# Where the roots of a second context are taken, and in which bank the row sums of an attention step lie

## The chip, the cores and the metric

The kernel runs on the 8 cores of one Trainium2 chip, the same program on each, with a share of the batch of its own and no traffic between cores. The metric is the device time of the slowest core in microseconds.

## The reference

One block of cross attention and one gated feed-forward network, in float32, for a batch of 32 (each core takes 4):

```python
h = layernorm(x)                       # (32, 112, 256), no weights
lat = layernorm(h) * w_l + b_l
ctx = layernorm(ctx_1024) * w_c + b_c  # (32, 375, 256)
q, k, v = lat @ Wq, *split(ctx @ Wkv)  # 16 heads of 64
attn = clip(q @ k.T / 8, -11, 11)
out = softmax(attn) @ v                # per head
x = x + out @ Wo + bo
f = silu(x1 @ w1 * s1) * (x1 @ w2 * s2)    # x1 = layernorm(x)
f = gelu(f @ h1 * t1); f = gelu(f @ h2 * t2)
return x + f @ w3 * s3
```

The layer norms need one over the root of a variance for every row; the softmax needs the sum of the clipped exponentials of every row, by which the product with the values is divided.

## The kernel before

**Tiling.** A core has 4 batch entries (contexts). A context has 8 pairs of heads, so there are 32 pairs, and the attention runs in 8 steps t of 4 pairs: an even step holds the lower, an odd step the upper pairs of a context. Operands of the projections are split into a high and a low part, and each product is three matmuls. Everything goes through 8 PSUM banks of 512 columns. The order of all work on TensorE is a list of units, written out by hand in `users_of_group` (L121); engine programs follow it with semaphores.

**Units.** ("S", t) sums the rows: two matmuls of a block matrix with `folded_hi` and `folded_lo`. ("P", t) is the product of probabilities and values of step t. ("QK", g) are the scores of pair g, in two banks. ("V", ...) and ("K", ...) are projections of values and keys, three and four to a step, ("Q", m) queries, ("W", e) the output projection of a context, ("X", e, k) the transposes of a normalised context, ("T", e) transposes of finished rows, ("Z", 0) a small check of weights.

**Order on TensorE.** `group(t)` (L794) issues S(t-1), P(t-1), the scores of four pairs, then values, keys, and what else the step has: in step 0 queries and the transposes of context 1, in steps 2, 4 and 6 the output projection of a finished context. Step 0 has two units of keys and four of queries.

**Banks.** `banks_of` (L170) gives each unit its bank. Scores have three slots of two banks (`slot_bank`), pair g in slot g mod 3, and X, W, T and Z borrow banks of these slots. K, V, Q, S and P after the prologue take turns in the two banks of a ring (`RING`, L161). Before a unit is written, TensorE waits until the unit that was in that bank before has been read (`open_banks`, L599): keys, values and queries are emptied by ScalarE, S by VectorE's reciprocal (`rden_ready`), P by VectorE's `norm_o`, scores by ScalarE's exp. With nine ring units to a step from step 1 on, P(t) comes into the bank of the last keys of step t, and the first values of step t+1 come into that of S(t).

**Order on VectorE.** In step t (L1372): the low parts of finished rows if there are any, `reciprocal_of_sums(t-1)` (L1232, 448 columns from PSUM), `norm_o(t-1)`, the split of a transposed context in odd steps, the clips of four pairs, (in step 0: the normalising of context 1), `sum_chunks` and `fold_sums(t)`, which write `folded_hi` and `folded_lo`, `tail_of_o(t-1)`, and then by step: in step 0 a low part of weights, in step 1 the cut of `wo` and statistics of context 2, in step 2 the normalising of context 2, in step 3 statistics of context 3 and the normalising of 112 finished rows, in step 5 the latter alone, in even steps the residual of a finished context (`finish`). Before step 0 come the low parts of `wq`, the last of them behind the statistics of context 1.

**Order on ScalarE.** In step t the emptying of a transposed context, the exps of four pairs, `head_of_o`, then the copies of values and keys out of the ring.

**Roots.** `normalise_ctx(e)` (L1143) subtracts mean and multiplies by the root's inverse. For context 0 the inverse root is computed on VectorE by `inverse_root_on_vector`, ten small operations, in the same function; for contexts 1 to 3 GpSimd computes it (`ctx_roots`, L559), 15 operations at the start of steps 0, 2 and 4 of its own loop, from the variances in `mv`. In its loop's step 1 GpSimd adds `bo` to the four blocks of `x` (L589).

Of the kernel before, what the change touches and what calls it, by code (L numbers as in the profile page):

```python
# [21 lines left out]
P = 128  # L22
KC = DIM // P
SC, SP_ = 3, P
# [41 lines left out]
GROUPS = E * PAIRS // GROUP  # L66
LAST_PAIRS = 2
PAIRS_OF = [list(range(GROUP * t, GROUP * (t + 1))) for t in range(GROUPS)]
FINAL = PAIRS_OF[-1][-LAST_PAIRS:]
SUMMED_OF = PAIRS_OF[:-1] + [PAIRS_OF[-1][:-LAST_PAIRS]]  # L70
NORM_AT = {0: 1, 2: 2, 4: 3}
VECTOR_ROOTS = (0,)
ROWS_AT = {5: 0, 6: 1}
LOOKS_BEFORE = {5: 2, 7: 3}
LOOKS_BEHIND = {4: 2, 5: 3, 6: 2}
# [14 lines left out]
def keys_of(t):  # L90

    e, half = divmod(t + 1, 2)
    return [(e, GROUP * half + n) for n in range(FIRST_KEYS - GROUP if t == 0 else 0, GROUP)] if t + 1 < GROUPS else []


def queries_of(t):
    return list(range(GROUP, PAIRS)) if t == 0 else []
# [18 lines left out]
def rows_of(t):  # L116

    return [ROWS_AT[t]] if t in ROWS_AT else []


def users_of_group(t):  # L121

    users = [("S", t - 1), ("P", t - 1)] if t else []
    users += [("QK", g) for g in PAIRS_OF[t]]
    values = [("V",) + u for u in values_of(t)]
    if t == GROUPS - 1:
        values.insert(0, ("Z", 0))
    users += values + [("K",) + u for u in keys_of(t)] + [("Q", m) for m in queries_of(t)]
    users += [("W", e) for e in output_of(t)] + [("X", e, k) for e in turns(t) for k in range(KC)]
    return users + [("T", e) for e in rows_of(t)]  # L130


PROLOGUE = ([("X", 0, k) for k in range(KC)] + [("K", 0, m) for m in range(GROUP)] + [("V", 0) + hc for hc in V_LOW]
# [24 lines left out]


RINGS, SLOTS = 2, 3  # L160
RING = [u for u in USERS if u[0] in "KVQSP" and u not in PROLOGUE]  # L161
PROBS, SUMS = 4, 4


def slot_bank(g, n):

    return RINGS + 2 * (g % SLOTS) + n


def banks_of(user):  # L170

    if user in PROLOGUE:
        return [PROLOGUE.index(user) % 8]
    if user in RING:
        return [RING.index(user) % RINGS]
    if user[0] == "QK":
        return [slot_bank(user[1], n) for n in range(2)]
    if user[0] == "X":
        return [slot_bank(PAIRS_OF[2 * user[1] - 1][2], user[2])]
    if user == ("Z", 0):  # L180
        return [slot_bank(FINAL[0] - 1, 0)]
    if user == ("W", E - 1):
        return [slot_bank(FINAL[1] + 1, 1)]
    if user == ("T", E - 1):
        return [slot_bank(FINAL[1], 1)]
    if user == ("T", E - 2):
        return [slot_bank(FINAL[1] + 1, 0)]
    if user[0] == "W":
        return [slot_bank(PAIRS_OF[2 * user[1] + 3][0], 0)]
    if user[0] == "T":  # L190
        return [slot_bank(PAIRS_OF[user[1] + 6][0], 1)]
    return [FF_BANKS[FF_UNITS.index(user) % 8]]
# [63 lines left out]
VECTOR_OPS = 9  # L256
# [25 lines left out]
def program(nc, io, out):  # L282
    ff_copy = nc.dram_tensor("ff_copy", [P, FF_COLS], F32, kind="Internal").ap()
    with ExitStack() as ctx:
# [40 lines left out]
        keys = sb("keys", [P, PAIRS, SKP])  # L325
# [145 lines left out]
        with nc.Block() as block:  # L471
# [121 lines left out]
            def _(pe):  # L593
# [109 lines left out]
                def sum_rows(t):  # L703

                    ps = open_unit(("S", t))
                    if t == GROUPS - 1:
                        pe.wait_ge(chunks_summed, twos_until(t))
                        for n, g in enumerate(SUMMED_OF[t]):
                            for h in range(2):
                                last = nc.tensor.matmul(ps[h * D:(h + 1) * D, n * NQ:(n + 1) * NQ], ones[0:SP_, :],  # L710
                                                        sums[:, g % SUMS, h, :], start=True, stop=True)
                    else:
                        pe.wait_ge(fold_cut, t + 1)
                        for n, part in enumerate((folded_hi, folded_lo)):
                            last = nc.tensor.matmul(ps[:, 0:GROUP * NQ], blocks_r[:], part[:].rearrange("p g n -> p (g n)"),  # L715
                                                    start=n == 0, stop=n == 1)
                    last.then_inc(unit_ready, 1)
# [48 lines left out]
                def transpose_rows(e):  # L766
                    ps = open_unit(("T", e))
                    pe.wait_ge(x1_normed, e + 1)
                    for k in range(KC):
                        last = nc.tensor.transpose(ps[:, k * NQ:(k + 1) * NQ], x1_n[:, e, k * P:(k + 1) * P],  # L770
                                                   ident[0:NQ, 0:NQ])
                    last.then_inc(unit_ready, 1)
# [20 lines left out]

                def group(t):  # L794
                    if t:
                        sum_rows(t - 1)
                        pv(t - 1)
                    for g in PAIRS_OF[t]:
                        qk(g)
                    if t == 1:  # L800
                        pe.wait_ge(tails["VH"], 1)
                    if t == GROUPS - 1:
                        sum_low_bits(0)
                    for unit in values_of(t):
                        project_v(*unit)
                    for unit in keys_of(t):
                        if t == 0:
                            pe.wait_ge(tails["K%d" % (unit[1] // 2)], 1)
                        project_k(unit[0], (unit[1],))
                    for m in queries_of(t):  # L810
                        pe.wait_ge(wq_cuts[m // 2], 1)
                        project_q(m)
                    for e in output_of(t):
                        project_o(e)
                    for e in turns(t):
                        transpose_ctx(e)
                    for e in rows_of(t):
                        transpose_rows(e)

                def views(exact):  # L820

# [309 lines left out]
            def _(dve):  # L1131
                def ctx_stats(e):
# [7 lines left out]
                    for c in range(SC):  # L1140
                        nc.vector.bn_aggr(mv[0:SP_, c, :], stats[0:SP_, c, :]).then_inc(mv_ready, 1)

                def normalise_ctx(e):  # L1143
                    if e in VECTOR_ROOTS:
                        done = rstd_ready if e else ctx0_rstd
                        dve.wait_ge(mv_ready, SC * (e + 1))
                        inverse_root_on_vector(nc, dve, rstd[0:SP_], mv[0:SP_, :, 1:2], [work[0:SP_, 0:SC, k:k + 1] for k in range(3)],
                                               vector_newton, 2 * e * VECTOR_OPS, done)
                        dve.wait_ge(done, 1)
                    else:  # L1150
                        dve.wait_ge(rstd_ready, e)
                    if e:

                        wait_ready(dve, ("X", e - 1, KC - 1))
                    for c in range(SC):
                        nc.vector.tensor_scalar(ctx_n[:, c, :], ctx_in[e % len(ctx_in)][:, c, :], mv[0:SP_, c, 0:1], rstd[0:SP_, c, :],  # L1156
                                                ALU.subtract, ALU.mult).then_inc(ctx_normed, 1)
# [192 lines left out]
                nc.vector.memset(x_mv[:], 1.0).then_inc(set_up, 1)  # L1350
                dve.wait_ge(set_up, 6)
                ctx_stats(0)
                normalise_ctx(0)
                tail("K0")
                split_first_ctx()
# [16 lines left out]
                for t in range(GROUPS):  # L1372
                    if t and rows_of(t - 1):
                        tail_rows(rows_of(t - 1)[0])
                    if t:
                        reciprocal_of_sums(t - 1)
                        norm_o(t - 1)
                        for e in turns(t - 1):
                            split_ctx(e)
                    if t == GROUPS - 1:  # L1380
                        look_for_low_bits(0)
                    for g in PAIRS_OF[t]:
                        if g == FINAL[1]:
                            set_inexact(0)
                        clip(g)
                    if t == 0:
                        normalise_ctx(NORM_AT[t])
                    for g in SUMMED_OF[t][::2]:
                        sum_chunks(g)
                    if t < GROUPS - 1:  # L1390
                        fold_sums(t)
                    if t:
                        tail_of_o(t - 1)
                    if t and t in NORM_AT:
                        normalise_ctx(NORM_AT[t])
                    if t == 0:
                        tail("VH")
                    if t == 1:
                        for half in range(2):
                            cut_wo(half)  # L1400
                    if t + 1 in NORM_AT:
                        ctx_stats(NORM_AT[t + 1])
                    if t % 2 and t > 1:
                        normalise_rows(t // 2 - 1)
                    for e in output_of(t):
                        finish(e)
# [104 lines left out]
```

## Time and profile before

| | before |
|---|---|
| median of 3 runs | 233.76 us (233.65 to 236.93) |
| the profiled execution | 232.59 us |
| its span, slowest core | 230.8 us (cores 227.9 to 230.8) |
| TensorE busy | 221.5 us, 96% |
| VectorE busy | 168.8 us, 73% |
| ScalarE busy | 110.2 us, 48% |
| GpSimd busy | 15.8 us, 7% |

The profile is of one execution, on core 3. Times in rows are microseconds from the start of the span. PE is TensorE's matmuls, PEld its weight loads (two queues of one engine), DVE is VectorE, ACT ScalarE, POOL GpSimd, SP the queue that issues transfers. Step 0 of the attention begins at about 26.8, step 7 at about 133, and the feed-forward network at about 154.

### The profile page before, as it was taken

Reading aid. Unit: us, or ns where it says so; the run is one execution under the profiler, and the core shown is the slowest. Engines: PE = TensorE matmul, PEld = TensorE weight load, DVE = VectorE, ACT = ScalarE, POOL = GpSimd, SP = SyncE. Lnnn points to the kernel's source line nnn. Section 1 sums busy time; section 2 is a strip of 40 time slices with the busy share of each in tenths; the row PEclk is TensorE's granted clock in tenths of the full one; section 3 lists DMA queues with packets and bytes.
Section 4 is the critical chain, followed back from the end, with each engine's and each line's share of the span. In section 5 each row is a group of like instructions: output and inputs, shape, how many; then the busy total and the mean of one; then the engine's idle time right before and its main releaser. Section 6 shows DMA issues by size and latency. Waiting matters only on the chain.

```text
span 230.8 us, 5287 instructions; the slowest of 8 cores (227.9 to 230.8 us)
## 1 busy us (share of the span) xinstructions
PE 221.5 (96%) x2172; PEld 202.4 (88%) x2172; DVE 168.8 (73%) x347; ACT 110.2 (48%) x197; POOL 15.8 (7%) x65
## 2 busy tenths in 40 slices
PE   7999997999999999999999999999999999999990
PEld 7888896898899898998988997999999989999990
DVE  3999599999967999949999388857999731333341
ACT  2478686543632635478486696129651121212200
POOL 2000570002300013000000000000000000000000
PEclk9999999999999999999999999999999999999998
DMA  6999787777667777677685000999100000000002
GB/s 124 258 363 310 215 160 164 160 157 154 145 196 215 231 212 231 184 183 160 136 178 121 3 3 1 229 288 329 70 0 0 3 0 0 0 0 3 0 22 64
DMA packets 13098, 30.41 MB, mean 132 GB/s; under 512 B 1424, under 2 KB 2960, under 8 KB 12816
## 3 DMA queue, kind: packets, MB, share of 16 engines
q1 hardware_dynamic: 12672, 29.68, 49.0%
q10 hardware_dynamic: 400, 0.36, 0.5%
q8 instruction: 19, 0.31, 0.5%
q14 instruction: 7, 0.06, 0.1%
HBM read 29.58 MB, written 11.99 MB: 180 GB/s over the span
## 4 chain that ended last, share of the span: by engine, by line
PE 82%; DVE 8%; DMA 4%; ACT 2%; issue 1%; SPq 1%
PE banks L613 32%; PE banks L826 27%; PE banks L697 8%; PE banks L728 8%; DMA raw_kv_VL<-in_wkv_VL_dram 4%; PE banks L892 3%; ACT probs L1018 1%; DVE ctx_n L1156 1%; PE banks L715 1%; DVE wkv_lo L1338 1%; DVE x_n L1198 1%; DVE x_stats L1186 1%; PE banks L621 1%; DVE sums L1218 1%; DVE folded L1226 1%
## 5 line engine op out<-in xcount | busy, mean ns | idle before, releaser
L1123 ACT ACTIVATE full<-banks,smalls 128x448 f32<-128x448 f32 x16 | 10.0, 635 | 39.3 <-PE banks L826 39.3
L1018 ACT ACTIVATE probs<-banks 128x672 f32<-128x672 f32 x32 | 21.0, 735 | 14.1 <-PE banks L697 14.0
L826 PE MATMUL banks<-b_lo,h 128*128 128x448 f32 x64 | 23.4, 365 | 0.0
L826 PE MATMUL banks<-b_hi,h 128*128 128x448 f32 x64 | 23.4, 365 | 0.0
L826 PE MATMUL banks<-a_hi,ff_early 128*128 128x448 f32 x64 | 23.3, 364 | 0.0
L826 PE MATMUL banks<-a_lo,ff_early 128*128 128x448 f32 x64 | 23.2, 362 | 0.0
L1235 DVE RECIPROCAL oT<-banks 128x448 f32<-128x448 f32 (+1 forms) x8 | 22.2, 2773 | 1.3 <-PE banks L715 1.3
L971 ACT COPY keys<-banks 128x375 f32<-128x375 f32 x32 | 15.0, 472 | 15.5 <-PE banks L613 15.5
L697 PE MATMUL banks<-q_full,keys 64*64 64x112 f32 x768 | 21.6, 260 | 0.0
L697 PEld LDWEIGHTS banks<-q_full,keys 64*64 64x64 f32 x768 | 19.1, 133 | 2.2 <-issue 0.6
L975 ACT COPY v<-banks 128x512 f32<-128x512 f32 x24 | 14.1, 588 | 14.0 <-PE banks L613 14.0
L613 PE MATMUL banks<-ctxT_hi,wkv_hi 128*128 128x376 f32 x60 | 20.4, 339 | 0.1
L613 PE MATMUL banks<-ctxT_hi,wkv_lo 128*128 128x376 f32 x60 | 20.1, 335 | 0.0
L613 PE MATMUL banks<-ctxT_lo,wkv_hi 128*128 128x376 f32 x60 | 20.1, 335 | 0.0
L728 PEld LDWEIGHTS banks<-probs,v 128*64 128x64 f32 x360 | 17.4, 136 | 2.6 <-ACT keys L971 1.4
L613 PE MATMUL banks<-wkv_hi,ctxT_hi 128*128 128x512 f32 x48 | 19.5, 407 | 0.0
L728 PE MATMUL banks<-probs,v 128*64 128x112 f32 x360 | 19.1, 261 | 0.3
L613 PE MATMUL banks<-wkv_hi,ctxT_lo 128*128 128x512 f32 x48 | 18.7, 390 | 0.0
L613 PE MATMUL banks<-wkv_lo,ctxT_hi 128*128 128x512 f32 x48 | 18.7, 390 | 0.0
L1205 DVE TENSOR_SCALAR probs<-probs 128x672 f32<-128x672 f32 x32 | 15.3, 522 | 3.0 <-ACT probs L1018 2.4
L1450 DVE CAST a_hi<-full 128x448 fp32r<-128x448 f32 x8 | 3.1, 393 | 17.6 <-ACT full L1123 17.6
L826 PE MATMUL banks<-f_hi,ff_early 128*128 128x448 f32 (+2 forms) x46 | 14.0, 323 | 0.0
(176 smaller groups left out, 490.6 us busy)
## 6 DMA issues: line engine op xcount, KB each, us to landing
ff_copy<-in_ff_dram SPq DMA_DIRECT2D x44, 256.0 KB, 5.0
ff_early<-ff_copy SPq DMA_DIRECT2D x12, 512.0 KB, 4.9
h<-ff_copy SPq DMA_DIRECT2D x8, 512.0 KB, 10.0
ctx_in<-in_ctx_dram SPq DMA_DIRECT2D x3, 384.0 KB, 14.5
raw_q<-in_wq_dram SPq DMA_DIRECT2D x4, 256.0 KB, 9.6
raw_o<-in_wo_dram SPq DMA_DIRECT2D x1, 1024.0 KB, 14.1
w<-ff_copy SPq DMA_DIRECT2D x1, 1024.0 KB, 16.1
raw_kv_K<-in_wkv_K_dram SPq DMA_DIRECT2D x3, 256.0 KB, 9.6
```

Source lines behind the costliest of these rows:

```text
L613: last = nc.tensor.matmul(out, a, b, start=start and n == 0, stop=stop and n == len(passes) - 1)
L697: last = nc.tensor.matmul(banks[first:first + HALF, slot_bank(g, h), c * NQ:(c + 1) * NQ], keys[rows, m, c * SP_ + first:c * SP_ + first + ...
L728: last = nc.tensor.matmul(ps[h * D:(h + 1) * D, n * NQ:(n + 1) * NQ], v[0:KEYS_IN[c], c, 2 * (g % PAIRS) + h, :], probs[0:KEYS_IN[c], g % ...
L826: made = nc.tensor.matmul(ps[:, cols], w_of(w[:, k, m * P:(m + 1) * P]), x_of(part[i][:, k, cols]), start=first and i == 0, stop=last and ...
L892: made = nc.tensor.matmul(ps[r][0:NQ, 0:DIM], x_of(act_a[i][:, k, r * NQ:(r + 1) * NQ]), w_of(w3_tile[:, k, :]), start=k + i == 0, stop=k ...
L971: nc.scalar.copy(keys[:, m, 0:SK], bank(("K", e, m))[:, 0:SK]).then_inc(act_emptied, 1)
L975: nc.scalar.copy(v[:, c, 8 * half:8 * half + 8, :], bank(("V", e, half, c))[0:SP_, :].rearrange("p (h d) -> p h d", d=D)).then_inc(act_emp ...
L1018: nc.scalar.activation(probs[:, g % PROBS].rearrange("p h c n -> p h (c n)"), banks[0:SP_, first:first + 2, 0:SC * NQ], ACT.Exp).then_inc( ...
L1123: nc.scalar.activation(full[:, m % 2, :], bank((name, m))[:, 0:ROWS], ACT.Gelu, scale=s[:, m:m + 1]).then_inc(act_emptied, 1)
L1205: nc.vector.tensor_scalar(p, p, float(np.exp(-CLIP)), float(np.exp(CLIP)), ALU.max, ALU.min).then_inc(clipped, 1)
L1235: nc.vector.reciprocal(rden[:, cols], bank(("S", t))[:, cols]).then_inc(rden_ready, 1)
L1450: nc.vector.tensor_copy(dst[0][:, m, :], full[:, m % 2, :]).then_inc(hidden_heads, 1)
```

## The change

Two things. The inverse roots of context 1 are computed on VectorE, by the same ten operations as those of context 0, in step 0 ahead of the clips; GpSimd no longer computes them. And S(t), for t from 0 to 6, leaves the ring for the first bank of the second pair of scores of step t+1. In steps 1, 3 and 5 it is issued ahead of the last keys of step t, in steps 0, 2, 4 and 6 at the end of the step, where it stood before as the first unit of the next. S(7) stays in the ring. With eight ring units to a step, P(t) now has the bank of the keys before the last, and the first values of step t+1 that of the last keys. VectorE's reciprocals, folds and clips keep their order.

```diff
-VECTOR_ROOTS = (0,)
+VECTOR_ROOTS = (0, 1)
+def sums_early(t):
+    return t % 2 == 1 and t < GROUPS - 1
 def users_of_group(t):
-    users = [("S", t - 1), ("P", t - 1)] if t else []
+    users = [("P", t - 1)] if t else []
...
+    keys = [("K",) + u for u in keys_of(t)]
+    if sums_early(t):
+        keys.insert(-1, ("S", t))
...
-    return users + [("T", e) for e in rows_of(t)]
+    return users + [("T", e) for e in rows_of(t)] + ([] if sums_early(t) or t == GROUPS - 1 else [("S", t)])
-RING = [u for u in USERS if u[0] in "KVQSP" and u not in PROLOGUE]
+RING = [u for u in USERS if (u[0] in "KVQP" or u == ("S", GROUPS - 1)) and u not in PROLOGUE]
 def banks_of(user):
...
+    if user[0] == "S":
+        return [slot_bank(PAIRS_OF[user[1] + 1][1], 0)]
 def group(t):
     if t:
-        sum_rows(t - 1)
         pv(t - 1)
...
     for unit in keys_of(t):
...
+        if sums_early(t) and unit == keys_of(t)[-1]:
+            sum_rows(t)
         project_k(unit[0], (unit[1],))
...
+    if t < GROUPS - 1 and not sums_early(t):
+        sum_rows(t)
+def ctx_roots(e):
+    dve.wait_ge(mv_ready, SC * (e + 1))
+    inverse_root_on_vector(nc, dve, rstd[0:SP_], mv[0:SP_, :, 1:2], [work[0:SP_, 0:SC, k:k + 1] for k in range(3)],
+                           vector_newton, 2 * e * VECTOR_OPS, rstd_ready if e else ctx0_rstd)
 def normalise_ctx(e):
-    if e in VECTOR_ROOTS:
...
+    if e:
+        dve.wait_ge(rstd_ready, e)
     else:
-        dve.wait_ge(rstd_ready, e)
+        dve.wait_ge(ctx0_rstd, 1)
...
 for t in range(GROUPS):
...
+    if t == 0:
+        ctx_roots(NORM_AT[t])
     for g in PAIRS_OF[t]:
...
         clip(g)
```

## Rows read from the trace of the kernel before

**Rows 1.** Matmuls in order of time: start, us, line, operation, [idle before <- releaser].
```profile
38.66 0.44 PE L715 MATMUL banks<-folded_hi,blocks_r 128*128 128x448 f32 x1 [1.40 <-DVE folded_lo L1230]
...
51.69 0.34 PE L613 MATMUL banks<-ctxT_hi,wkv_hi 128*128 128x376 f32 x1
```

**Rows 2.** Waits of the weight loads: line <- whom: us in total, times, longest.
```profile
PEld banks L728 <- ACT keys L971: 1.4, 3, 0.5
```

**Rows 3.** Weight loads in order of time, around the first values of step 4.
```profile
90.37 0.19 PEld L613 LDWEIGHTS banks<-wkv_hi,ctxT_hi 128*128 128x128 f32 x1 [0.21 <-DVE oT L1235]
```

**Rows 4.** Stretches: length, busy us (instructions) of PE, PEld, DVE, ACT, POOL; clock, DMA, GB/s.
```profile
31.40:58.40 27.00, 25.45 (x360) 22.69 (x362) 26.39 (x41) 14.94 (x27) 4.13 (x13) 1.00 0.74 156
37.20:38.60 1.40, 0.06 (x1) 0.00 (x0) 1.33 (x4) 1.40 (x3) 0.00 (x0) 1.00 0.77 181
71.30:90.30 19.00, 18.85 (x332) 17.04 (x330) 18.32 (x37) 8.98 (x17) 2.93 (x15) 1.00 0.77 234
102.90:120.80 17.90, 17.90 (x298) 16.31 (x300) 17.26 (x32) 13.46 (x26) 0.00 (x0) 1.00 0.75 155
```

**Rows 5.** GpSimd in order of time, behind the roots of context 1.
```profile
30.38 3.19 POOL L589 TENSOR_TENSOR x<-x,bo_rows 112x256 f32<-112x256 f32 x4
```

**Rows 6.** Clips of step 0, by their tile: ns min/median/max, first and last start.
```profile
L1205 DVE TENSOR_SCALAR probs<-probs x4: 509/510/1074, 28.5 to 30.4; 128x672 f32<-128x672 f32 x4
```

**Rows 7.** VectorE in order of time, step 0 and the first reciprocal.
```profile
28.49 1.76 DVE L1205 TENSOR_SCALAR probs<-probs 128x672 f32<-128x672 f32 x3 [2.21 <-ACT probs L1018]
...
31.39 2.33 DVE L1156 TENSOR_SCALAR ctx_n<-ctx_in,mv,rstd 128x256 f32<-128x256 f32 x3
...
37.88 0.62 DVE L1230 TENSOR_TENSOR folded_lo<-folded,folded_hi 128x448 fp32r<-128x448 f32 x1
...
39.56 2.95 DVE L1235 RECIPROCAL oT<-banks 128x448 f32<-128x448 f32 x1
```

**Rows 8.** VectorE in order of time, steps 1 to 7.
```profile
50.79 0.62 DVE L1230 TENSOR_TENSOR folded_lo<-folded,folded_hi 128x448 fp32r<-128x448 f32 x1
...
55.48 2.93 DVE L1235 RECIPROCAL oT<-banks 128x448 f32<-128x448 f32 x1
...
66.05 1.05 DVE L1156 TENSOR_SCALAR ctx_n<-ctx_in,mv,rstd 128x256 f32<-128x256 f32 x3
...
71.26 2.96 DVE L1235 RECIPROCAL oT<-banks 128x448 f32<-128x448 f32 x1 [0.64 <-PE banks L715]
...
87.36 2.95 DVE L1235 RECIPROCAL oT<-banks 128x448 f32<-128x448 f32 x1
...
117.92 2.95 DVE L1235 RECIPROCAL oT<-banks 128x448 f32<-128x448 f32 x1
...
134.28 2.95 DVE L1235 RECIPROCAL oT<-banks 128x448 f32<-128x448 f32 x1
```

**Rows 9.** Chain that ended last: the latents' roots, first and last of ten operations.
```profile
15.25 0.17 DVE x_work L236
...
16.85 0.17 DVE x_rstd L253
```

**Rows 10.** The tile of `bo`: its issue (last number: when), and landing.
```profile
L524 SPq DMA_DIRECT2D bo_rows<-in_bo_dram x1: 429/429/429, 9.7 to 9.7; - x1
...
DMA to landing us min/median/max: 14.1/14.1/14.1
```

**Rows 11.** Chain that ended last: scores of steps 1, 2, 4, 6, 7.
```profile
41.77 2.67 PE banks L697 x96
...
55.99 2.86 PE banks L697 x96
...
87.82 2.56 PE banks L697 x96
...
119.40 2.64 PE banks L697 x96
...
136.45 2.56 PE banks L697 x96
```

More of the change, by code:

```diff
@@ L127, in users_of_group @@
         values.insert(0, ("Z", 0))
-    users += values + [("K",) + u for u in keys_of(t)] + [("Q", m) for m in queries_of(t)]
+    keys = [("K",) + u for u in keys_of(t)]
+    if sums_early(t):
+        keys.insert(-1, ("S", t))
+    users += values + keys + [("Q", m) for m in queries_of(t)]
     users += [("W", e) for e in output_of(t)] + [("X", e, k) for e in turns(t) for k in range(KC)]
-    return users + [("T", e) for e in rows_of(t)]
+    return users + [("T", e) for e in rows_of(t)] + ([] if sums_early(t) or t == GROUPS - 1 else [("S", t)])
 PROLOGUE = ([("X", 0, k) for k in range(KC)] + [("K", 0, m) for m in range(GROUP)] + [("V", 0) + hc for hc in V_LOW]
@@ L1141, in ctx_stats @@
                         nc.vector.bn_aggr(mv[0:SP_, c, :], stats[0:SP_, c, :]).then_inc(mv_ready, 1)
+                def ctx_roots(e):
+                    dve.wait_ge(mv_ready, SC * (e + 1))
+                    inverse_root_on_vector(nc, dve, rstd[0:SP_], mv[0:SP_, :, 1:2], [work[0:SP_, 0:SC, k:k + 1] for k in range(3)],
+                                           vector_newton, 2 * e * VECTOR_OPS, rstd_ready if e else ctx0_rstd)
                 def normalise_ctx(e):
-                    if e in VECTOR_ROOTS:
[L1145 to L1149, printed above, removed]
+                    if e:
+                        dve.wait_ge(rstd_ready, e)
                     else:
-                        dve.wait_ge(rstd_ready, e)
+                        dve.wait_ge(ctx0_rstd, 1)
                     if e:
@@ L1352, in _ @@
                 ctx_stats(0)
+                ctx_roots(0)
                 normalise_ctx(0)
```

## The prediction

> **What bounds the kernel now.** TensorE is busy for 96% of the span (the table above), so time is won where TensorE waits in its own order, and lost where a new wait is put into that order. I read the waits of TensorE's two queues first. One gap stands in the attention steps: 1.40 us ahead of S(0), until `folded_lo` of step 0 is written [rows 1]. The weight loads of P wait three times for ScalarE's copy of keys, 1.4 us together [rows 2]: in an odd step the keys end with a unit whose bank P takes next. One load of values, at 90.37, waited 0.21 us for VectorE's reciprocal [rows 3].
>
> Then I read VectorE's order of time, as it writes `folded_lo` and the reciprocals, R(t). From 31.4, behind the last clip of step 0, to the end of R(1) at 58.41 it is busy 26.39 of 27.00 us, from R(2) to the end of R(3) 18.32 of 19.00, from R(4) to R(5) 17.26 of 17.90 [rows 4]: in these stretches it runs by its own order. What is worth seeing: the roots of context 1 are not what it waited for. GpSimd does them ahead of its four adds of `bo`, and these start at 30.38 [rows 5], so the roots were there before the last clip began, which waited for its exp. But that clip takes 1.07 us where the others take 0.51 [rows 6], and the three operations of `ctx_n` behind it take 2.33 us [rows 7] where three of the same shape in step 2 take 1.05 [rows 8]: the slow ones are those beside GpSimd's adds.
>
> **The change part by part.** *The roots on VectorE.* Ten small operations, as for the latents: from 15.25 to 17.02, 1.77 us [rows 9]. They go into the 2.21 us in which VectorE waits for the first exp [rows 7], at the end of that order of `wq` tails, so TensorE's queries are not behind them; 0.4 us is left. GpSimd loses 15 operations, and its adds can start when `bo` lands, 9.7 + 14.1 = 23.8 us [rows 10]; 3.19 us contended, they end by 27.0. That is before the first clip at 28.49. So the clip falls to 0.51 and `ctx_n` to 1.05: VectorE gains 0.56 + 1.28 = 1.84 us, call it a. This is a gain by contention, not by a wait for the roots. The bounds: a is 0 if the adds meet the clips again; 1.84 if they are clear of them. Below 0 is at most some 0.4: the roots would have to be so late that the four clips, which can catch up with the exps, still end late. I take 1.84, as the adds' start has its row.
>
> The Trainium skill (GPSIMD Engine Reference, section Specifications) says that GpSimd's SBUF interfaces are shared with VectorE and that instructions with two SBUF inputs contend too. By that rule, which the clip of 1.07 us bears out, the adds would now slow two `wq_lo` and some roots: half of 3.19 us, less the 0.4 left and another 0.4 of waiting between the two tails, delays the first clip by some 0.8 us, and a would be nearer 1.5.
>
> *Step 0 to 1.* `folded_lo` ends at 37.88 + 0.62 = 38.50 [rows 7], less 1.84 at 36.66. TensorE is free at 38.66 - 1.40 = 37.26 [rows 1]. The whole 1.40 goes, and P(0) and the scores of step 1 come as much earlier. S(0) keeps its place in the order, only its bank is new.
>
> *The new wait.* S(t) now lies in the first bank of the second pair of scores of step t+1. So these scores wait until R(t) has read it. Before, the first to wait for R(t) was the first unit of values, behind all four pairs: a pair takes 2.56/4 = 0.64 us [rows 11], so the same reciprocal is now wanted three pairs, 1.92 us, earlier. Behind the waiting scores stand, in TensorE's queue, two more pairs, then values and keys; ScalarE's exps and VectorE's clips of those pairs wait for them. R(t)'s place in VectorE's order has not changed. That S comes earlier in odd steps buys nothing there, since VectorE gets to R late in these steps: behind the cut of `wo`, the statistics of a context, and the normalising of rows. So for each step: second pair = end of R + 0.06 (the load at 90.37 against R's end, 87.36 + 2.95 = 90.31 [rows 3, 8]); first values = that + 1.92, against their start before, which is the start of the scores and their duration [rows 11].
> - Step 1: R(0) ends at 39.56 + 2.95 - 1.84 = 40.67 [rows 7]; the second pair is wanted at 41.77 - 1.40 + 0.64 = 41.01. No stall.
> - Step 2: R(1) ends at 55.48 + 2.93 - 1.84 = 56.57 [rows 8]. Wanted at about 55.99 - 1.40 - 0.3 + 0.64 = 54.9, so a stall of 1.7 to 1.9 us. Values at 56.63 + 1.92 = 58.55, before 55.99 + 2.86 = 58.85: -0.3, of which 0.1 may be the slower scores of that step (2.86). I take -0.2. With smaller a it is 1.64 - a: all that step 0 won ends here.
> - Step 3: R(2) follows directly behind S(2), and before it VectorE stood idle [rows 8]; it ends 71.26 + 2.96 = 74.22, when the second pair is due. Nothing but a restart.
> - Step 4: R(3) stands in VectorE's own order behind R(2), so it ends at 90.31 as before. Scores' second pair 90.37 (wanted at 88.2), values at 92.29 against 87.82 + 2.56 = 90.38: +1.91.
> - Step 5: as step 3.
> - Step 6: the same between R(4) and R(5), which ends at 117.92 + 2.95 = 120.87, values at 122.85 against 119.40 + 2.64 = 122.04: +0.81.
> - Step 7: R(6) ends at 134.28 + 2.95 = 137.23, second pair 137.29, wanted at 136.45 + 0.64 = 137.09: +0.20.
>
> *S ahead of the last keys, and ring parity.* P now takes the bank of the keys before the last, already copied, so its waits go; that is in the "wanted" times, and where the stall follows it is worth nothing. S(1) is wanted at the start of the last keys, 51.69 [rows 1], some 1.5 earlier now; `folded_lo` of step 1 ends at 50.79 + 0.62 - 1.84 = 49.57 [rows 8]: no wait. Same instructions, same copies: nothing else.
>
> A restart of TensorE after each of four stalls costs between nothing and 0.25 us (0.06 and a weight load of 0.19 [rows 3]); I take 0.05 each, as that load shows matmuls close behind it, 0.2 in all. **Sum:** -0.2 + 1.91 + 0.81 + 0.20 + 0.2 = +2.9 us. The profiled execution took 232.59 us (span 230.8), the median of runs is 233.76, 1.17 above; I add the sum to the median: 236.7 us.
>
> **Rivals.**
> *The gain is kept.* If R(1), R(3) and R(5) were done when the second pair comes, the idle 1.40, two to three waits of P (1.4/3 = 0.47 on the weight queue [rows 2], less a load of 0.19, so 0.3 each on TensorE) and the 0.21 at 90.37 would go: -2.2, 231.5 us. For it: the waits that go are real [rows 1 to 3]. Against it: R(1) and R(3) would have to end 1.8 and 2.2 us earlier, and the change moves nothing in VectorE's order behind step 0. It decides at 0 us of slack between R's end and the second pair. Chance 0.07.
> *Standstill.* Stalls half as long, as VectorE finds gaps that I don't see, cancel the gains: 233.8. Chance 0.08.
> *The adds only change victims.* `bo` lands late or the adds run beside clips and `ctx_n` as before: a = 0, and step 2 costs +1.64 in place of -0.2: +4.7, 238.5 us. For it: nothing but the landing time holds them off. Against: 4.7 us from landing to the first clip. Chance 0.11.
> *The clock falls in the stalls.* Two stalls of about 2 us; if the granted clock went from 2.4 to 1.2 GHz behind each, the three pairs (1.92 us) and some 4 us of values would take twice as long, +6 each: about 248.7 us. Against it: in the gap from 37.2 to 38.6, and in each other stretch of that view, the granted clock is 1.00 [rows 4]; a stall of 2 us is not in the trace. The Trainium skill (TensorE: Matmul & The Clock Gate, Part 1) says that the throttled clock is the default and activity releases it; the trace has not shown that here. Chance 0.04.
>
> **How the numbers follow.** The forecast has 0.70: 236.7. Its own ends are the restarts (up to +0.8), a smaller by a few tenths and stalls mis-sized by a few tenths each: 235.2 to 238.0. The range reaches up to the adds' case, 238.6; left out are the kept gain, the standstill and the clock, 0.19. About 2% is what a measurement of this kernel can tell from no change, 4.7 us: slower from 238.4, which half of the adds' case, the clock and a tail reach: 0.12. Faster by 4.7 us is in no case: 0.01. Within 2%: 0.87, though I expect it on the slow side.
>
> **What would show it.** In the profile after: no idle time ahead of the row sums of step 0; `ctx_n` of context 1 near 1.05 us, GpSimd's adds before 28; score matmuls (L697's counterpart) that wait for the reciprocal, some 1.8 us in step 2, 2.2 in step 4, 0.9 in step 6, 0.2 in step 7; first values of step 2 near 58.6, of step 4 near 92.2, of step 6 near 124.7. I am wrong if the scores show no wait for the reciprocal, if step 0's folding is not earlier by over a microsecond, or if a reciprocal starts earlier in VectorE's order.

## The result, and the profile after

The changed kernel takes 237.83 us (median of 6 runs, 237.28 to 259.61), the kernel before in the same call 233.70 (6 runs, 233.04 to 237.32). The ratio is 1.0185, 95% interval 1.015 to 1.0219: slower, by 4.1 us, where the forecast was 2.9; whether it is more than 2% the runs do not resolve. Side, range and the mechanism of the new wait held; the sum was 1.2 us short, by a term that it did not have. Slow runs, in which cores show a lower granted clock (the 259.61), are in no ratio.

The profiled execution took 237.35 us, span 235.5 us, on core 0. The rows of before are core 3's, so I read core 3 first: same core, granted clock 1.000 after and 0.996 before. Lines have moved: scores are L707 (before L697), projections L623 (L613), row sums L725 (L715), P L738 (L728), the reciprocal L1249 (L1235), `folded_lo` L1244 (L1230). The chain of waits of core 3, in order of time (start, us, what):

```profile
50.50 0.41 PE banks L725 x2
50.91 1.04 PE banks L623 x6
...
54.42 0.74 PE banks L707 x24
55.16 1.71 issue
56.87 1.96 PE banks L707 x72
58.82 11.31 PE banks L623 x66
...
73.66 2.59 PE banks L707 x96
...
87.61 0.74 PE banks L707 x24
88.35 2.05 issue
90.40 1.96 PE banks L707 x72
92.36 11.31 PE banks L623 x66
...
107.19 2.59 PE banks L707 x96
...
121.32 0.74 PE banks L707 x24
122.06 0.83 issue
122.89 1.96 PE banks L707 x72
124.85 11.31 PE banks L623 x66
...
140.12 1.96 PE banks L707 x72
142.08 0.12 PE banks L788 x2
```

Where one row of 96 score matmuls stood [rows 11], there are now 24 (the first pair), a gap, and 72 (three pairs). The gaps are 1.71, 2.05 and 0.83 us, and in steps 3 and 5 the 96 stand together, as forecast. "Issue" names no releaser here; that the gap ends with the reciprocal is read from VectorE: R(1) starts at 53.84 and takes 2.92 us, end 56.76, the second pair goes on at 56.87; R(3) ends at 87.35 + 2.95 = 90.30, the pair at 90.40. S(1) stands ahead of the last six matmuls of keys, at 50.50, early and of no use: VectorE comes to R(1) 2.93 us after it is done.

By the starts of the values core 3 stands against [rows 11] at 58.82 to 58.85 in step 2 (-0.03), at 92.36 to 90.38 in step 4 (+1.98), at 124.85 to 122.04 in step 6 (+2.81), and the end of step 7's scores at 142.08 to 139.01 (+3.07). Its TensorE ends at 228.28 after and at 225.21 before: +3.07 again, so nothing behind step 7 adds or gives back.

Core 0 decides the time of this execution, and it has one thing more. Windows of 2 us around the stall of step 4, core 0 (busy time of each engine with its count, granted clock, DMA share, GB/s):

```profile
core 0: us, PE busy (x) PEld busy (x) DVE busy (x) ACT busy (x) POOL busy (x), PEclk, DMA share, GB/s
90.00:92.00 2.00, 1.26 (x51) 1.29 (x55) 1.68 (x3) 0.34 (x1) 0.00 (x0) 0.98 0.73 289
92.00:94.00 2.00, 2.00 (x33) 1.63 (x26) 1.02 (x2) 1.61 (x3) 0.00 (x0) 0.50 0.64 131
94.00:96.00 2.00, 2.00 (x8) 1.58 (x7) 1.78 (x4) 0.73 (x3) 0.00 (x0) 0.67 0.96 307
96.00:98.00 2.00, 2.00 (x11) 1.64 (x10) 1.90 (x4) 1.06 (x2) 0.00 (x0) 1.00 0.92 170
```

and the same stretch of core 3, of which two rows do:

```profile
92.00:94.00 2.00, 2.00 (x23) 1.56 (x15) 1.69 (x4) 1.77 (x5) 0.00 (x0) 1.00 0.89 240
94.00:96.00 2.00, 2.00 (x10) 1.68 (x9) 1.93 (x4) 1.15 (x2) 0.00 (x0) 1.00 0.89 318
```

On core 0 the granted clock is 0.50, the level of 1.2 GHz, behind the stall, and back at 1.00 from 96. Its chain of waits shows the price:

```profile
87.97 0.74 PE banks L707 x24
88.71 2.03 issue
90.74 2.59 PE banks L707 x72
93.33 12.26 PE banks L623 x66
```

The three pairs take 2.59 us in place of 1.96, the projections 12.26 in place of 11.31: 0.63 + 0.95 = 1.58 us. Cores 1, 4 and 7 show the same fall, cores 2, 3, 5 and 6 none. By cores 0 to 7 TensorE ends at 224.76, 225.15, 225.01, 225.21, 224.70, 225.36, 225.16, 225.01 before and at 230.27, 229.25, 228.42, 228.28, 230.23, 228.44, 227.99, 229.80 after: +2.8 to +3.4 where the clock stayed (mean 3.1), +4.1 to +5.5 where it fell. Not all of that difference is clock: on cores 0, 2 and 4 the second pair of step 1 waits 0.27 to 0.28 us for R(0), and cores 0 and 4 gained least in step 0 (below).

The whole account of the profiled execution: core 0's TensorE ends 5.06 later than core 3's did before. Of this, 3.07 are what core 3 lost too, 1.58 the clock, and 0.34 is that core 0 is so much later than core 3 at the values of step 2 (59.16 against 58.82). The store behind it is 0.36 shorter (5.23 against 5.59), 0.06 lies outside the span: 4.76 = 237.35 - 232.59.

Step 0, VectorE's order on core 3 (start, us, engine, line, operation, tiles; idle time before in brackets):

```profile
25.77 0.92 DVE L1358 TENSOR_TENSOR wq_lo<-raw_q,wq_hi 128x512 fp32r<-128x512 f32 x1 [0.23 <-ACT wq_hi L1045]
26.61 0.69 DVE L246 TENSOR_SCALAR newton_work<-mv 128x3 f32<-128x3 f32 x1
...
28.73 0.16 DVE L263 SCALAR_TENSOR_TENSOR rstd<-newton_work,rstd 128x3 f32<-128x3 f32 x1
28.81 1.64 DVE L1219 TENSOR_SCALAR probs<-probs 128x672 f32<-128x672 f32 x3
30.60 0.51 DVE L1219 TENSOR_SCALAR probs<-probs 128x672 f32<-128x672 f32 x1 [0.15 <-ACT probs L1031]
31.03 1.05 DVE L1170 TENSOR_SCALAR ctx_n<-ctx_in,mv,rstd 128x256 f32<-128x256 f32 x3
...
36.24 0.62 DVE L1244 TENSOR_TENSOR folded_lo<-folded,folded_hi 128x448 fp32r<-128x448 f32 x1
...
37.92 2.95 DVE L1249 RECIPROCAL oT<-banks 128x448 f32<-128x448 f32 x1
```

The last clip is at 0.51 and `ctx_n` at 1.05, as forecast [rows 6 to 8]. `folded_lo` starts at 36.24 against 37.88 [rows 7]: 1.64 us earlier on this core. On the eight cores it is 0.82 to 2.24 earlier (1.24 or less on cores 0, 2 and 4), mean 1.57, where I took 1.84. GpSimd's adds on core 3:

```profile
23.55 3.73 POOL L599 TENSOR_TENSOR x<-x,bo_rows 112x256 f32<-112x256 f32 x4 [16.28 <-DMA bo_rows<-in_bo_dram]
```

They start when `bo` lands, at 23.55 (forecast 23.8), but now beside the last low parts of `wq` and the first root: 3.73 us against 3.19, and those get longer in turn (0.92 the second `wq_lo`, 0.69 the first operation of the roots, where most of the later ones take 0.16 or 0.17). On core 0, where `bo` lands at 24.77, three operations of the roots take 0.65 to 0.70 and the clips start at 29.68.

### The profile page after: what moved, and what is told of

The parts are those of the page before. It is cut to its first block, busy times and chain, and to the rows that moved or that the text cites. A ratio compares the mean times of both kernels' runs of the same rounds, so it can differ in the third digit from the quotient of the medians.

```text
span 235.5 us, 5282 instructions; the slowest of 8 cores (231.6 to 235.5 us)
## 1 busy us (share of the span) xinstructions
PE 222.6 (95%) x2172; PEld 203.4 (86%) x2172; DVE 170.4 (72%) x357; ACT 110.9 (47%) x197; POOL 11.8 (5%) x50
## 3 DMA queue, kind: packets, MB, share of 16 engines
q1 hardware_dynamic: 12672, 29.68, 49.4%
## 4 chain that ended last, share of the span: by engine, by line
PE 79%; DVE 10%; DMA 4%; issue 3%; SPq 1%; ACT 0%
PE banks L623 31%; PE banks L839 27%; PE banks L707 8%; PE banks L738 7%; DMA x<-in_x_dram 4%; PE banks L905 3%; DVE oT L1249 1%; PE banks L725 1%; DVE wkv_lo L1352 1%; DVE probs L1219 1%; DVE x_stats L1200 1%; DVE x_n L1212 1%; DVE wq_lo L1358 1%; PE banks L631 1%; DVE sums L1232 1%
## 5 line engine op out<-in xcount | busy, mean ns | idle before, releaser
L1031 ACT ACTIVATE probs<-banks 128x672 f32<-128x672 f32 x32 | 21.6, 731 | 16.2 <-PE banks L707 16.2
L707 PE MATMUL banks<-q_full,keys 64*64 64x112 f32 x768 | 22.5, 265 | 5.0 <-issue 4.6
L707 PEld LDWEIGHTS banks<-q_full,keys 64*64 64x64 f32 x768 | 19.4, 135 | 7.6 <-issue 6.4
L1249 DVE RECIPROCAL oT<-banks 128x448 f32<-128x448 f32 (+1 forms) x8 | 22.2, 2774 | 1.3 <-PE banks L725 1.3
L623 PE MATMUL banks<-ctxT_hi,wkv_hi 128*128 128x376 f32 x60 | 20.4, 339 | 0.2 <-DVE wkv_lo L1352 0.2
L623 PE MATMUL banks<-wkv_hi,ctxT_hi 128*128 128x512 f32 x48 | 20.1, 419 | 0.0
L623 PE MATMUL banks<-ctxT_lo,wkv_hi 128*128 128x376 f32 x60 | 20.1, 335 | 0.0
L623 PE MATMUL banks<-ctxT_hi,wkv_lo 128*128 128x376 f32 x60 | 20.1, 335 | 0.0
L623 PE MATMUL banks<-wkv_lo,ctxT_hi 128*128 128x512 f32 x48 | 19.1, 398 | 0.0
L738 PE MATMUL banks<-probs,v 128*64 128x112 f32 x360 | 19.1, 261 | 0.0
L738 PEld LDWEIGHTS banks<-probs,v 128*64 128x64 f32 x360 | 17.4, 136 | 1.9 <-issue 1.7
L623 PE MATMUL banks<-wkv_hi,ctxT_lo 128*128 128x512 f32 x48 | 19.0, 396 | 0.0
```

Source lines behind the costliest of these rows:

```text
L623: last = nc.tensor.matmul(out, a, b, start=start and n == 0, stop=stop and n == len(passes) - 1)
L707: last = nc.tensor.matmul(banks[first:first + HALF, slot_bank(g, h), c * NQ:(c + 1) * NQ], keys[rows, m, c * SP_ + first:c * SP_ + first + ...
L1031: nc.scalar.activation(probs[:, g % PROBS].rearrange("p h c n -> p h (c n)"), banks[0:SP_, first:first + 2, 0:SC * NQ], ACT.Exp).then_inc( ...
L1249: nc.vector.reciprocal(rden[:, cols], bank(("S", t))[:, cols]).then_inc(rden_ready, 1)
```

## The experiments

The theory: the roots' part gains by taking VectorE's clips and `ctx_n` out of GpSimd's way; the bank's part loses because a score pair now waits for R(t), whose place in VectorE's order has not changed; and behind the longest of these waits some cores lose clock. Rivals: a wait for the roots themselves; a loss by the order of S or the ring.

**The two parts alone.** e1_roots_only is the kernel before with the roots' part, e2_sums_only the changed kernel without it.

```diff
 # e1, from the kernel before
-VECTOR_ROOTS = (0,)
+VECTOR_ROOTS = (0, 1)
 ...
+                    if t == 0:
+                        ctx_roots(NORM_AT[t])
 # e2, from the changed kernel
-VECTOR_ROOTS = (0, 1)
+VECTOR_ROOTS = (0,)
 ...
-                    if t == 0:
-                        ctx_roots(NORM_AT[t])
```

> Only the roots of context 1 move to VectorE; S stays in the ring, at the start of the next step. Theory (the roots' part is a gain, the bank of S the whole loss): the folding of step 0 ends some 1.5 us earlier, the 1.40 us ahead of S(0) go, no score matmul waits for a reciprocal, and the gain lasts to the end because R(3) still ends just when the values of step 4 want it: 1.2 to 1.4 us less than before, ratio 0.994 to 0.995. Rival (VectorE's own order decides steps 2 and 4 whatever step 0 wins): the gain is given back at the values of step 2 or 4, which then wait for R(1) or R(3) longer than 0.21 us: ratio 0.999 to 1.000.

> Only S moves (bank of the second pair, ahead of the last keys in odd steps); the roots of context 1 stay on GpSimd, so its adds run beside the last clip and ctx_n of step 0. Theory: the scores wait for R(1) some 2.1 us, for R(3) 2.0, for R(5) 0.8; VectorE's advance a is 0, so first values of step 2 come 1.6 later than before, and the end 4.4 later on a core whose clock stays at 1.00, with 1 to 1.5 more for each step in whose stall the clock of the slowest core falls: 238 to 241 us, ratio 1.019 to 1.030. Rival (the roots on VectorE are the loss, the bank is harmless): ratio 0.997 to 1.003.

Measured: e1 231.58 us against 232.38, ratio 0.9962 (0.9939 to 0.9985), a gain, but short of the 0.994 to 0.995 that I expected. e2 238.64, ratio 1.0248 (1.021 to 1.0285), as expected. In e2 the 1.4 us ahead of S(0) is back, the stalls are 1.67 to 1.72, 2.03 to 2.07, 0.80 to 0.85 and 0.14 to 0.15, and the clock fell behind the second of them on cores 2, 3 and 4. So the bank's part costs the time and the roots' part gives some back; the two kernels with the bank's part differ by 1.0248 - 1.0185 = 0.0063, 1.5 us, near a, though the two intervals leave about 1 us open. TensorE's ends agree: on the cores whose clock stayed they are 4.6 us later than before in e2 and 3.1 in the changed kernel.

e1 gains less than its TensorE did in step 0. On cores 0, 2 and 5 of its profile the scores of step 5 wait for an exp up to 2.0 us. ScalarE's order on core 5:

```profile
97.39 0.47 ACT L971 COPY keys<-banks 128x375 f32<-128x375 f32 x1 [0.57 <-PE banks L613]
101.86 1.06 ACT L1007 ACTIVATE seen<-ff_early 128x1024 bf16<-128x1024 uint16 x1 [3.99 <-DMA ff_early<-ff_copy]
...
107.45 0.71 ACT L1018 ACTIVATE probs<-banks 128x672 f32<-128x672 f32 x1
```

`ff_early`, the first weights of the feed-forward network, is loaded during the attention, and ScalarE looks through it for low bits (`look_early`, L1007) at the end of step 4 and ahead of step 5's exps. On this core the load lands at 101.8; ScalarE stands 3.99 us, and the first exp of step 5, at 107.45, is late. An earlier TensorE meets a load that is no earlier; on this core it is even later (its last part is issued at 95.0, before at 89.4). This execution, 233.88, is among the slowest of e1, and the other five cores show no such wait, so it is not shown how much of the median is lost here.

**Contention or a wait for the roots.** e3_adds_held leaves the roots on GpSimd and only holds its adds back:

```diff
 # e3, from the kernel before
                         pool.wait_ge(x_normed, E)
+                        pool.wait_ge(wo_cut, 2)
```

> The kernel before, with one wait more on GpSimd: its four adds of bo start only when the cut of wo is done (step 1), so nothing of GpSimd runs beside the last clip and ctx_n of step 0, while the roots of context 1 stay on GpSimd. Theory (contention, not a wait for the roots): the last clip falls from 1.07 to 0.51 us, the three ctx_n from 2.33 to 1.05, the folding of step 0 ends 1.8 us earlier and the 1.40 us go: the same as with the roots on VectorE, ratio 0.994 to 0.995. Rival (VectorE waited for the roots): ctx_n starts when it did, the 1.40 us shrink by no more than what the ctx_n themselves get faster, 0.3 us or less on the time, ratio 0.999 to 1.000.

Measured: 231.50, ratio 0.9972 (0.9946 to 0.9999). Between the two expectations the time alone does not decide; the trace does. VectorE on core 4 (before, on this core: 2.33 us for the three `ctx_n`, `folded_lo` at 37.43):

```profile
30.32 0.54 DVE L1206 TENSOR_SCALAR probs<-probs 128x672 f32<-128x672 f32 x1 [0.15 <-ACT probs L1019]
30.78 1.05 DVE L1157 TENSOR_SCALAR ctx_n<-ctx_in,mv,rstd 128x256 f32<-128x256 f32 x3
...
35.99 0.63 DVE L1231 TENSOR_TENSOR folded_lo<-folded,folded_hi 128x448 fp32r<-128x448 f32 x1
```

The roots end on GpSimd as before (the last at 30.30), and `ctx_n` is quick and `folded_lo` early all the same; ahead of S(0) no core waits. It was the adds, not the roots: the first rival falls.

**The stall of step 4, made shorter.** In e4_s3_third_pair S(3) alone lies in the bank of the third pair, so R(3) is wanted one pair later.

```diff
 # e4, from the changed kernel
-        return [slot_bank(PAIRS_OF[user[1] + 1][1], 0)]
+        return [slot_bank(PAIRS_OF[user[1] + 1][2 if user[1] == 3 else 1], 0)]
```

> The changed kernel, but S(3) alone lies in the first bank of the third pair of step 4 instead of the second, so one more pair of scores (0.65 us) is ahead of the wait for R(3). Theory (in step 4 the stall of 2.03 us, and behind it the clock that falls to 0.50 on some cores): the stall falls to 1.3 to 1.4 us, like the one of step 2 no core's clock falls behind it, and the slowest core gains 0.65 + 1.5: 1.5 to 2.2 us less than the changed kernel, ratio to before 1.009 to 1.012. Rival (the clock falls in that stage for another reason, not by this stall): some cores still show 0.50 behind step 4, and only 0.65 is gained, ratio 1.015 to 1.017.

Measured: 235.10, ratio 1.0116 (1.0083 to 1.015), as expected. The chain of its slowest core:

```profile
87.48 1.31 PE banks L707 x48
88.79 1.48 issue
90.27 1.38 PE banks L707 x48
91.65 11.32 PE banks L623 x66
```

and the stretch behind the stall, same core (columns as above):

```profile
92.00:94.00 2.00, 2.00 (x11) 1.61 (x10) 1.85 (x4) 1.59 (x3) 0.00 (x0) 1.00 0.82 238
```

48 matmuls stand ahead of the gap in place of 24, the gap is 1.48 in place of some 2.05, and the clock is 1.00 there on all eight cores. By the two ratios the kernel is 1.0185 - 1.0116 = 0.0069, 1.6 us, faster than the changed one: 0.6 is the pair, and the other 1.0 fits the clock on the slowest core, which is the term missing from my sum. The two intervals leave about 1 us of that open; the clock rows of the eight cores, not the times, show that the fall is gone with the shorter stall.

**R earlier.** If the loss is R's place, it should go when R(1), R(3) and R(5) are done in their own steps. e5_reciprocal_early puts them behind `tail_of_o`. e6_early_and_looks also gives the two looks of step 4 to VectorE in step 6; e7_roots_and_looks has these looks and the roots' part, but not the bank's.

```diff
 # e5, from the changed kernel
                     if t:
-                        reciprocal_of_sums(t - 1)
+                        if not sums_early(t - 1):
+                            reciprocal_of_sums(t - 1)
 ...
                         tail_of_o(t - 1)
+                    if sums_early(t):
+                        dve.wait_ge(o_split, t)
+                        reciprocal_of_sums(t)
 # e6 on top of e5; e7 on top of e1
-LOOKS_BEHIND = {4: 2, 5: 3, 6: 2}
+LOOKS_BEHIND = {5: 3, 6: 2}
+VECTOR_LOOKS = 2
 ...
+                    if t == 6:
+                        look_early_on_vector()
```

> The changed kernel, but R(1), R(3) and R(5) stand in VectorE's order of their own step, right behind tail_of_o, instead of at the start of the next step; S, its bank and the roots stay as changed. Theory (the loss is the place of R in VectorE's order, not the bank): R(t) ends before P(t) does, no score matmul of steps 2, 4 and 6 waits over 0.2 us, no clock falls to 0.50, and up to step 4 TensorE is 2 us ahead of the kernel before. What is left of it at the end is bounded by another wait seen with the roots alone: on cores whose ff_early lands at 98 to 102, ScalarE's looks at it hold the exps of step 5, so 0.7 to 1.5 us less than before, ratio 0.993 to 0.997. Rival (the bank of the second pair is a loss in itself, by the order of banks or exps): scores still wait a microsecond or more in those steps, ratio 1.004 or above.

> As the one with the early reciprocals, and two of ScalarE's twelve looks at the early weights, those at the end of step 4, go to VectorE at the end of step 6, where it stood idle for 4.6 us. Theory (behind the stalls, the landing of ff_early through ScalarE's looks is the next bound): the exps of step 5 no longer start late, the 2 us of steps 0 to 4 last to the end, 1.8 to 2.4 us less than before, ratio 0.990 to 0.992. Rival (the looks are not what holds step 5, or something behind them does): as with the early reciprocals alone, ratio 0.994 to 0.997.

> The roots of context 1 on VectorE alone, S as in the kernel before, and the two looks of step 4 on VectorE in step 6. Theory: the roots' part gives its 1.4 us to the end when step 5 is not held: ratio 0.993 to 0.995; what the kernel with early reciprocals and these looks gains beyond that, 0.5 to 1.0 us, is the bank's own share (the waits of P for keys, 0.3 us twice, and of values for R(3), 0.2). Rival (the bank has no gain of its own): the two kernels with these looks are equal within 0.2 us.

Measured: e5 239.32 against 233.62, ratio 1.0182 (1.0115 to 1.0248): no gain, my expectation missed. TensorE's waits on its slowest core, core 3 (line, releaser: total us, times, longest):

```profile
PE banks L707 <- ACT ctx_f L970: 2.3, 1, 2.3
PE banks L707 <- DVE f_lo L1314: 2.2, 1, 2.2
...
PE banks L707 <- ACT probs L1031: 1.4, 1, 1.4
```

No score waits for a reciprocal for more than 0.3 us any more; two other waits have come. R(5) now stands ahead of the normalising of finished rows, so their low part `f_lo`, which the scores of step 6 stand behind, is 2.2 us late, on every core. And TensorE, now early, meets the looks in step 5, as in e1, on four cores (`ff_early` lands at 103.25 on this one; `ctx_f`, the emptying of a transposed context, stands behind looks in ScalarE's order like the exps). Behind that wait the clock fell too:

```profile
106.00:108.00 2.00, 1.09 (x24) 1.08 (x24) 1.69 (x4) 1.97 (x5) 0.00 (x0) 0.69 0.68 170
108.00:110.00 2.00, 0.56 (x14) 0.28 (x10) 0.42 (x2) 2.00 (x4) 0.00 (x0) 0.50 0.70 134
```

e6: 234.74, ratio 1.006 (1.0029 to 1.0091), missed as well: `f_lo` stays 2.2 us late. e7: 232.23, ratio 0.993 (0.9893 to 0.9966), as expected: with the looks moved the roots' part gives 1.4 us by the medians, but the interval overlaps that of e1, so what the moved looks add is not resolved. I had expected e6 to be 0.5 to 1.0 us faster than e7; it is 2.5 us slower.

**Finished rows ahead of R(5), or later.** e8_rows_first is e6 with `normalise_rows` ahead of R(5), and with two looks of step 5 behind the first copies of values; e9_rows_first_only has that order of rows without any move of looks; e10_rows_later is e8 with the rows of context 1 normalised in step 6.

```diff
 # e8, on top of e6 (e9: these lines on top of e5)
+                    if t == 5:
+                        normalise_rows(t // 2 - 1)
                     if sums_early(t):
 ...
-                    if t % 2 and t > 1:
+                    if t % 2 and t > 1 and t != 5:
 # e8, the looks
-LOOKS_BEFORE = {5: 2, 7: 3}
+LOOKS_BEFORE = {7: 3}
+LOOKS_BETWEEN = {5: 1, 6: 1}
 # e10, in place of e8's lines at t == 5
+                    if t == 6:
+                        normalise_rows(1)
```

> As the one with early reciprocals and two looks on VectorE, with two more edits: in step 5 the normalising of finished rows stands ahead of R(5) instead of behind it, and the two looks that stood ahead of the exps of step 5 come behind the first copy of values in steps 5 and 6. Theory (the early R(5) had put the low part of finished rows, f_lo, 2.2 us late for the first scores of step 6 on every core, and the landing of ff_early held the exps of step 5 on some): no score matmul waits over 0.4 us, no clock falls, the 2 us of steps 0 to 4 last to the end, ratio 0.989 to 0.992. Rival (moving R early costs VectorE as much elsewhere as the stalls did): another wait of a microsecond or more in steps 5 to 7, ratio 0.997 or above.

> As the one with early reciprocals, with the normalising of rows ahead of R(5) in step 5, and ScalarE's looks where the changed kernel has them. Theory: the 2.2 us wait for f_lo in step 6 goes on every core, and what is left is the hold of step 5 by the landing of ff_early through the looks, 0 to 2 us by core, with a fallen clock where it is longest: ratio 0.996 to 1.006. Rival (the looks do not matter, the order of step 5 was all): as the kernel with both edits, 0.989 to 0.993.

> As the one with rows first in step 5, but the normalising of finished rows of step 5 stands in step 6, where VectorE was idle, so that R(5) and f_lo follow the folding of step 5 directly. Theory (in step 5 VectorE's own work between R(4) and f_lo, 17.7 us, had become the bound of the first scores of step 6, 1.5 us late): f_lo ends by 117.2 on the slowest core, no score matmul waits over 0.8 us, and the bank's change then beats the kernel before: ratio 0.989 to 0.994. Rival (something behind step 6 gives it back again): no wait over 0.8 us in step 6 but one of a microsecond behind it, ratio 0.997 or above.

Measured: e8 233.05 against 233.13, ratio 1.000 (0.9978 to 1.0023), not what I expected, but where the rival had it. Its scores of step 6, core 5:

```profile
119.06 2.60 PE L710 MATMUL banks<-q_full,keys 64*64 64x112 f32 x96 [1.53 <-DVE f_lo L1319]
```

and VectorE's order that leads there:

```profile
100.94 2.96 DVE L1254 RECIPROCAL oT<-banks 128x448 f32<-128x448 f32 x1 [0.64 <-PE banks L728]
...
115.72 2.95 DVE L1254 RECIPROCAL oT<-banks 128x448 f32<-128x448 f32 x1
118.59 0.33 DVE L1319 TENSOR_TENSOR f_lo<-banks,f_hi 128x224 fp32r<-128x224 f32 x1
```

From R(4) to `f_lo` VectorE works all but without a gap (17.34 of 17.98 us): with R(5) in it, step 5 holds more than TensorE leaves time for, in both orders tried. e9: 235.73, ratio 1.0106 (1.0058 to 1.0153), worse than expected. Its profiled execution, 237.14, shows a late `f_lo` on six cores (1.0 to 1.6 us) and waits for exps of step 5 on four, but took well over the median, so I rest nothing more on it. e10: 231.44 against 232.52, ratio 0.9951 (0.9935 to 0.9966), just outside the gain that I expected. The only wait of a score listed for its slowest core, core 1:

```profile
PE banks L710 <- ACT probs L1034: 0.4, 1, 0.4
```

So the stalls do go when R is early and VectorE's step 5 is made lighter, and TensorE ends at 223.4 to 224.0 on its eight cores against 224.7 to 225.4 before. S stands in the order and in the bank of the changed kernel here, so these are no loss in themselves. e1, e3, e7 and e10 beat the kernel before, each by under 2% (e3 barely, its interval ends at 0.9999), e10 with the bank's part in it. But e10 is no better than e7 without it (0.9951 and 0.993, overlapping intervals): what S ahead of the last keys is worth by itself, once its wait is gone, is not resolved.

## Why the prediction was right, and where it missed

- *The new wait.* Right. I forecast gaps of 1.7 to 1.9, 2.2, 0.9 and 0.2 us ahead of the second pair in steps 2, 4, 6 and 7; they are 1.71, 2.05, 0.83 and 0.14. e5, in which R alone comes earlier, and e10 have no wait of a score for R over 0.3 us, so the cause is R's place in VectorE's order. In step 1, where I had forecast none, three cores wait 0.27 to 0.28 us; core 3, whose rows I had used, does not. S(1) and S(3) early bought nothing, as said.
- *Steps 3 and 5.* Right: the 96 scores stand together, and each step keeps its lead or lag within 0.1 us (+1.98 at step 4's values, +1.92 at step 5's scores).
- *The 1.40 us ahead of S(0).* Right: it is gone from the waits, and back in e2.
- *a, the gain on VectorE.* Mis-sized: 1.84 taken, 1.57 measured on the mean of the cores. The step that failed is "I take 1.84, as the adds' start has its row": the start was right, and the adds end ahead of the first clip on every core (28.55 against 29.68 on core 0), but they slow `wq_lo` and one to three operations of the roots, and the first clip is late by that. The Trainium skill (GPSIMD Engine Reference, section Specifications) says that GpSimd shares its SBUF interfaces with VectorE; the 1.5 us that I worked out beside it agree with the 1.57 on the mean (0.82 to 2.24 by core). The sum loses little by this: step 2 gained 0.03 in place of 0.2.
- *The sum.* On core 3, whose rows I had used, +3.07 against +2.9; step 2 is the 0.17 (-0.03 against -0.2), and the stalls with what I took for restarts fit. On the four cores whose clock stayed it is 3.1 on average.
- *The clock in the stalls.* This is the term that I left out of the sum, as a rival at 0.04 with a price of +12. It came about in a small way: behind one stall of the two, on half of the cores, for 1.58 us on core 0. My price had each stall cost 6 us, since I let three pairs and 4 us of values run at half speed; the rows of core 0 show the first part of the pairs at full clock (0.98 up to 92) and the clock back at 96. My argument against it, a gap of 1.4 us at clock 1.00 [rows 1, 4], was too weak: the gap forecast for step 4 was longer than any in the attention steps of the trace. The same trace also had a fall behind idle time that I did not read: on core 3 TensorE ends at 225.21, and from 230 to 231 the clock is 0.50. Since the slowest core sets the time, a fall on a few cores is enough; e4 puts its share at about 1.0 us, loosely, and that is most of the 1.2 us that the sum lacked. That the time lies inside the range is in part luck: its width was there for restarts, for stalls mis-sized and for the adds' case, which hardly came, and not for the clock, which did. The rule of the Trainium skill that I cited (TensorE: Matmul & The Clock Gate, Part 1: the throttled clock is the default, and activity releases it) agrees with core 0's rows: 0.50 behind the idle time, and 1.00 again from 96 while the engine is busy.
- *The kept gain.* It needed R(1), R(3) and R(5) earlier, as said. What I had not seen is that other waits stand behind it: in e1 and e5 ScalarE's looks behind the load of `ff_early` hold an earlier TensorE on some cores, and an early R(5) makes `f_lo` late. e10 gains 1.1 us of the 2.2.
- *The adds only change victims, standstill.* Neither: the adds' new victims cost some 0.3 us of a, not all of it, and no stall is half as long.

## What to carry to other kernels

A result moved into another buffer is as late as its reader: list who must now wait for that reader, and compare the reader's end in its own engine's order with the new time at which the buffer is wanted, step by step. Where a forecast stall is longer than any in the trace, price a fall of the clock behind it on a few cores, because the slowest core counts. And when two engines slow each other, moving the work of one helps only as far as what it meets instead is off the path.

## What the hardware showed that I had not expected

Behind stalls of the same length some cores lost clock and others did not: 2.03, 2.03, 2.04 and 2.05 us on cores 0, 1, 4 and 7 with a fall to 0.50, 2.03, 2.05, 2.06 and 2.06 on cores 2, 3, 5 and 6 without; in e2 it was cores 2, 3 and 4. Behind gaps of 1.46 to 1.72 us no fall was seen. The wait of 2.2 us for `f_lo` ahead of step 6, on all eight cores, went with a fall on cores 2, 3, 5 and 7 in e5 and on cores 4 and 6 in e6. What separates the cores was not settled, and no run here was made for it.

GpSimd's four adds beside VectorE stretched operations of very different size: an operation on 3 elements a partition from 0.17 to 0.65 or 0.70 us, one on 672 from 0.51 to 1.07 [rows 6], three on 256 from 1.05 to 2.33 [rows 7, 8].

The same load of `ff_early` ended on different cores of one kernel at different times, as late as 101.8 in e1 and 103.25 in e5, and where it binds the cores part: TensorE ends at 222.7 to 226.6 by core in e1, against 224.7 to 225.4 before. Why the load differs was not settled.
